# Wave attention's similarities, values and output projection placed in the interleaved stream, and the clamp of the squared norms as a tensor-tensor maximum

### What does this kernel compute?

```python
def _L1_attn_ref(x, ...):                      # "wave attention", 1024 x 1024 weights for each batch
    Q, K, V = x @ Wq.T + bq, x @ Wk.T + bk, x @ Wv.T + bv
    theta_q, theta_k = Q * inv_w + phase_bias, K * inv_w + phase_bias
    sim = cos(theta_q) @ cos(theta_k).T + sin(theta_q) @ sin(theta_k).T
    weights = softmax(sim / sqrt(HEAD_DIM))
    return (weights @ V) @ Wo.T + bo

def _layer(x, ...):                            # twice: windowed attention (8 heads of 64, window 64), then an MLP
    q, k, v = split(shift_token(x) @ wqkv)
    q = q / clip(norm(q), 1e-12) * qs          # the squared norm is what the kernel clamps, at 1e-24
    k = k / clip(norm(k), 1e-12) * ksc
    ...

x = x + L0_attn(xn) * silu(L0_ffn(xn))         # block 0
xn = layernorm(x)
x = x + L1_attn(xn) * silu(L1_ffn(xn))         # block 1: the two branches both start from xn
```

### Which lines change?

The similarities, the values and the output projection of wave attention become a generator, and the aside is now `itertools.chain(similarities(b), block0(b + 1))`; the last batch's layers, which had an empty aside, get `similarities(B - 1)`. They go by four quarters of 256 queries: four steps with two key tiles each, whose exponentials go to 256 columns of each key tile in `p_att`, then the values of two query tiles. `p_att` is therefore 8 x 256 columns and has a place of its own (`rz`, which block 0 uses for two of its tiles), and `o_tt` and `att_c` lie in `top` and `aa`. All of it uses PSUM banks 6 and 7, those of block 0. `pulls` sets how many steps of the aside are taken at each point: eight in an iteration 0, 8 or 9 and five in the others, where it was four. `finish` and the copies of the new batch (`start`) run between the batches. Separately, the clamp of the squared norms compares with a tile that holds 1e-24 instead of with an immediate number.

```diff
-        r_c = sb("r_c", [P, T])
-        z_c = sb("z_c", [P, T])
+        rz = sb("rz", [P, 2 * T])
+        r_c, z_c = rz[:, 0:T], rz[:, T:2 * T]
+        p_att = rz[:, :].rearrange("p (k n) -> p k n", k=NT)
...
-        out_tt, gate_c, o_tt = as_t(work[:, 0:T]), work[:, T:2 * T], as_t(work[:, 2 * T:3 * T])
-        att_c = work[:, 3 * T:4 * T]
+        out_tt, gate_c = as_t(work[:, 0:T]), work[:, T:2 * T]
+        o_tt, att_c = as_t(top), aa[:, 0:T]
...
-        p_att = big[:, 0:NT * T].rearrange("p (k t) -> p k t", k=NT)
...
+        QUARTER = T // 4
+        SIM_SLOTS = 4 * 7 + 5
+        def pulls(n, place):
+            return (2, 2, 2, 2)[place] if n in (0, 8, 9) else (1, 1, 1, 2)[place]
...
-            def similarities(b, after):
+            def similarities(b):
 
                 pe.wait_ge(trig.sem, trig.at(b, 4))
-                for n in range(2 * NT):
-                    c, kt = n // NT, n % NT
-                    if n == 2:
-                        pe.wait_ge(y_done.sem, y_done.at(b * LAYERS, 0))
-                    if n == NT and after:
-                        finish(b)
-                    if n >= 4:
-                        pe.wait_ge(sim_exp.sem, sim_exp.at(b, n - 3))
-                    for f, (kf, qf) in enumerate([(e_b, e_a), (v_c, k_c)]):
-                        last = mm(ps[:, (n + 2) % 4, :], kf[:, kt * P:(kt + 1) * P], qf[:, c * HALF:(c + 1) * HALF],
-                                  start=(f == 0), stop=(f == 1))
-                    last.then_inc(sim_ps.sem, 1)
-
-            def middle_part(b, aside):
                 pe.wait_ge(va_sb.sem, va_sb.at(b, 1))
-                pe.wait_ge(out_done.sem, out_done.at(b, 0))
-                for m in range(NT):
-                    pe.wait_ge(sim_exp.sem, sim_exp.at(b, NT if m < NT // 2 else 2 * NT))
-                    if m >= 2:
-                        pe.wait_ge(pv_sb.sem, pv_sb.at(b, m - 1))
-                    for kt in range(NT):
-                        last = mm(ps[:, 4 + m % 2, 0:D + 1], p_att[:, kt, m * P:(m + 1) * P], v_att[:, kt, :],
-                                  start=(kt == 0), stop=(kt == NT - 1))
-                    last.then_inc(pv_ps.sem, 1)
-                    next(aside, None)
+                for q in range(4):
+                    for j in range(4):
+                        if j >= 2:
+                            pe.wait_ge(sim_exp.sem, sim_exp.at(b, 4 * q + j - 1))
+                        elif q:
+                            pe.wait_ge(pv_sb.sem, pv_sb.at(b, 2 * q + j - 1))
+                        for kt in (2 * j, 2 * j + 1):
+                            for f, (kf, qf) in enumerate([(e_b, e_a), (v_c, k_c)]):
+                                last = mm(ps[:, 6 + j % 2, kt % 2 * QUARTER:(kt % 2 + 1) * QUARTER], kf[:, kt * P:(kt + 1) * P],
+                                          qf[:, q * QUARTER:(q + 1) * QUARTER], start=(f == 0), stop=(f == 1))
+                        last.then_inc(sim_ps.sem, 1)
+                        yield
+                    yield
+                    for m in range(2):
+                        pe.wait_ge(sim_exp.sem, sim_exp.at(b, 4 * q + 4))
+                        for kt in range(NT):
+                            last = mm(ps[:, 6 + m, 0:D + 1], p_att[:, kt, m * P:(m + 1) * P], v_att[:, kt, :],
+                                      start=(kt == 0), stop=(kt == NT - 1))
+                        last.then_inc(pv_ps.sem, 1)
+                        yield
+                yield
                 pe.wait_ge(pv_sb.sem, pv_sb.at(b, NT))
-                turn8(0, lambda i: o_tt[:, i, :]).then_inc(at_ps.sem, 1)
+                turn8(6, lambda i: o_tt[:, i, :]).then_inc(at_ps.sem, 1)
+                yield
+                yield
                 pe.wait_ge(at_sb.sem, at_sb.at(b, 1))
-                two(4, w("ao"), att_c).then_inc(ao_ps.sem, 1)
+                two(6, w("ao"), att_c).then_inc(ao_ps.sem, 1)
+                yield
+                yield
+                pe.wait_ge(ao_sb.sem, ao_sb.at(b, 1))
...
-                if l == 0:
-                    pe.wait_ge(ao_sb.sem, ao_sb.at(b, 1))
...
-                    next(aside, None)
+                    for _ in range(pulls(n, 0)):
+                        next(aside, None)
...
             def batch(b, aside):
-                middle_part(b, aside)
                 for l in range(LAYERS):
                     layer_part(b * LAYERS + l, b, l, aside)
                 for _ in aside:
                     pass
+                finish(b + 1)
...
-            similarities(0, after=False)
             with pe.Fori(0, B - 1) as b:
-                batch(b, block0(b + 1))
-                similarities(b + 1, after=True)
-            batch(B - 1, iter(()))
-            finish(B)
+                batch(b, itertools.chain(similarities(b), block0(b + 1)))
+            batch(B - 1, similarities(B - 1))
 
...
+            def similarities(b):
+                for q in range(4):
+                    for j in range(4):
+                        yield
+                        act.wait_ge(sim_ps.sem, sim_ps.at(b, 4 * q + j + 1))
+                        fn(p_att[:, 2 * j:2 * j + 2, :], ps[:, 6 + j % 2, :].rearrange("p (k n) -> p k n", k=2), ACT.Exp,
+                           scale=D ** -0.5).then_inc(sim_exp.sem, 1)
+                    for _ in range(3):
+                        yield
+                yield
+                yield
+                act.wait_ge(at_ps.sem, at_ps.at(b, 1))
+                fn(halves(att_c), both(6), ACT.Identity, bias=v("bv")).then_inc(at_sb.sem, 1)
+                yield
+                yield
+                act.wait_ge(ao_ps.sem, ao_ps.at(b, 1))
+                fn(halves(s_att[:, :]), both(6), ACT.Identity, bias=v("bo")).then_inc(ao_sb.sem, 1)
+                yield
...
-            def similarities(b, after):
-                if after:
-                    finish(b)
-                    dve.wait_ge(out_done.sem, out_done.at(b, 0))
+            def start(b):
 
                 dve.wait_ge(y_c.sem, y_c.at(b, 1))
                 nc.vector.tensor_copy(y[:, :], xn1[:, :]).then_inc(y_in.sem, 1)
                 dve.wait_ge(y_in.sem, y_in.at(b, 1))
+                nc.vector.tensor_copy(h_s[0:64, :], y[0:64, :]).then_inc(copied.sem, 1)
                 dve.wait_ge(x_new.sem, x_new.at(b, 1))
                 nc.vector.tensor_copy(x_mid[:, :, :], x_in[:, :, :]).then_inc(x_mid_done.sem, 1)
-
-            def middle_part(b, aside):
-
-                for m in range(NT):
-                    dve.wait_ge(pv_ps.sem, pv_ps.at(b, m + 1))
-                    nc.vector.reciprocal(rden_att[:, m:m + 1], ps[:, 4 + m % 2, D:D + 1]).then_inc(pv_r.sem, 1)
-                    dve.wait_ge(pv_r.sem, pv_r.at(b, m + 1))
-                    ts_(o_tt[:, m, :], ps[:, 4 + m % 2, 0:D], rden_att[:, m:m + 1], None, ALU.mult).then_inc(pv_sb.sem, 1)
-                    next(aside, None)
                 dve.wait_ge(out_sent.sem, out_sent.at(b, 0))
 
+            def similarities(b):
+
+                for q in range(4):
+                    for _ in range(6):
+                        yield
+                    for m in range(2):
+                        i = 2 * q + m
+                        dve.wait_ge(pv_ps.sem, pv_ps.at(b, i + 1))
+                        nc.vector.reciprocal(rden_att[:, i:i + 1], ps[:, 6 + m, D:D + 1]).then_inc(pv_r.sem, 1)
+                        dve.wait_ge(pv_r.sem, pv_r.at(b, i + 1))
+                        ts_(o_tt[:, i, :], ps[:, 6 + m, 0:D], rden_att[:, i:i + 1], None, ALU.mult).then_inc(pv_sb.sem, 1)
+                        if m == 0:
+                            yield
+                for _ in range(5):
+                    yield
+
+                dve.wait_ge(ao_sb.sem, ao_sb.at(b, 1))
...
-                    ts_(ssq[:, i % 2, :], ssq[:, i % 2, :], 1e-24, None, ALU.max).then_inc(sq_cl.sem, 1)
+                    tt(ssq[:, i % 2, :], ssq[:, i % 2, :], least[:, :], ALU.max).then_inc(sq_cl.sem, 1)
...
```

More of the change, by code:

```diff
@@ L14 @@
+import itertools
 from contextlib import ExitStack
@@ L200, in build @@
         h_s = sb("h_s", [P, T])
+        least = sb("least", [P, 2 * HEADS])
         ssq = sb("ssq", [P, 2, 2 * HEADS])
@@ L611, in layer_part @@
                         scores(n - 1)
-                    next(aside, None)
+                    for _ in range(pulls(n, 1)):
+                        next(aside, None)
                     if n >= 2:
                         turn_p(n - 2)
-                    next(aside, None)
+                    for _ in range(pulls(n, 2)):
+                        next(aside, None)
                     if n >= 2:
                         values(n - 2)
-                    next(aside, None)
+                    for _ in range(pulls(n, 3)):
+                        next(aside, None)
                 pe.wait_ge(o_sb.sem, o_sb.at(li, NT))
@@ L870, in shift @@
                 fn(h_s[64:P, 1:T], y[64:P, 0:T - 1], ACT.Copy).then_inc(shifted.sem, 1)
-            def middle_part(b, aside):
```

(45 more changed lines are left out.)

### What does the profiler show before the change?

The page is one execution under the profiler, slowest core; times in us unless marked ns, Lnnn a source line. Parts: engine busy times, 40 slices in busy tenths (PEclk is TensorE's granted clock), DMA queues, the critical chain, the costliest instruction groups (busy, mean ns, idle before and its releaser), DMA issues.

```text
span 3559.9 us, 41142 instructions
## 1 busy us (share of the span) xinstructions
PE 2491.3 (70%) x15664; PEld 1427.7 (40%) x15792; DVE 2020.2 (57%) x3057; ACT 1579.6 (44%) x2379; POOL 875.9 (25%) x420
## 2 busy tenths in 40 slices
PE   3576766867677667766678666786766867668776
PEld 2243344443444434443344433443334433344433
DVE  4238466474755747466563655737466384663564
ACT  3236544373444534445344553435544355443443
POOL 0004141141411314023140322304132041411331
PEclk7688888988889888888898888898888988879887
DMA  1000000100001000000000000000000100101010
GB/s 53 0 27 19 22 17 5 37 17 22 18 2 40 14 25 17 25 19 11 27 14 31 15 19 19 11 31 18 17 22 8 34 15 17 25 5 33 21 30 11
DMA packets 47150, 72.53 MB, mean 20 GB/s; under 512 B 6225, under 2 KB 22993, under 8 KB 46673
## 3 DMA queue, kind: packets, MB, share of 16 engines
q1 hardware_dynamic: 46928, 69.57, 7.4%
HBM read 33.90 MB, written 4.19 MB: 11 GB/s over the span
## 4 chain that ended last, share of the span: by engine, by line
PE 45%; DVE 25%; ACT 15%; issue 13%; POOL 2%; SPq 0%; DMA 0%; POOLq 0%; ACTq 0%; DVEq 0%
PE ps L506 6%; PE ps L346 6%; PE ps L649 5%; ACT big L705 5%; PE ps L622 4%; PE ps L518 3%; DVE big L1266 3%; ACT L705 3%; PE ps L352 3%; PE ps L545 3%; DVE ssq L1270 2%; PE ps L655 2%; PE ps L590 2%; PE ps L546 2%; PE ps L607 2%
## 5 line engine op out<-in xcount | busy, mean ns | idle before, releaser
L705 ACT ACTIVATE big<-ps 128x512 f32<-128x512 f32 x896 | 497.3, 595 | 606.2 <-PE ps L545 252.5
L1389 POOL TENSOR_TENSOR work<-work,big 128x1024 f32<-128x1024 f32 x128 | 300.9, 2351 | 1548.7 <-DVE big L1266 1548.7
L1385 POOL TENSOR_TENSOR work<-work,rden 128x1024 f32<-128x1024 f32 x128 | 248.9, 1945 | 744.9 <-DVE rden L1289 744.9
L1262 DVE TENSOR_TENSOR work<-ps,rotary_tables 128x1024 f32<-128x1024 f32 x128 | 155.7, 1216 | 316.9 <-ACT big L705 316.8
L1393 POOL TENSOR_TENSOR work<-work,rn 128x1024 f32<-128x1024 f32 x128 | 265.9, 2077 | 162.2 <-ACT rn L705 162.2
L607 PE MATMUL ps<-layer_w,h_s 128*128 128x512 f32 x256 | 158.4, 704 | 208.3 <-ACT big L705 208.3
L1287 DVE TENSOR_REDUCE den<-work 128x8 f32<-128x1024 f32 x128 | 155.6, 1216 | 210.1 <-ACT work L705 209.1
L590 PE MATMUL ps<-big,v_shift 128*64 128x64 f32 x2048 | 178.2, 250 | 136.3 <-ACT big L705 136.3
L590 PEld LDWEIGHTS ps<-big,v_shift 128*64 128x64 f32 x2048 | 161.8, 163 | 170.7 <-issue 170.7
L346 PE MATMUL ps<-z_c,front_w 128*128 128x512 f32 x256 | 155.1, 737 | 84.1 <-DVE z_c L1073 54.6
L649 PE MATMUL ps<-big,mlp_w 128*128 128x512 f32 (+1 forms) x384 | 193.6, 656 | 0.0
(11 more groups left out here) (213 smaller groups left out, 4950.1 us busy)
## 6 DMA issues: line engine op xcount, KB each, us to landing
v_shift<-v_win SPq DMA_DIRECT2D x240, 128.0 KB, 2.3
mlp_w<-in_mlps SPq DMA_DIRECT2D x16, 533.0 KB, 5.2
layer_w<-in_layers SPq DMA_DIRECT2D x32, 256.0 KB, 3.8
layer_w<-in_layers SPq DMA_DIRECT2D x16, 512.0 KB, 4.9
x_in<-in_x SPq DMA_DIRECT2D x8, 512.0 KB, 4.7
out<-work SPq DMA_DIRECT2D x8, 512.0 KB, 3.7
big<-in_table SPq DMA_DIRECT2D x1, 2048.0 KB, 9.9
front_w<-in_front SPq DMA_DIRECT2D x1, 1408.0 KB, 5.7
```

The lines of the kernel that those rows point to most:

```text
L705: return nc.scalar.activation(out, in_, func, **more)
L1385: add(p, p, each(rden[:, i % 2, :], P), ALU.mult).then_inc(p_norm.sem, 1)
L1389: add(rot[:, i % 2, :], rot[:, i % 2, :], rot_sin, ALU.add).then_inc(rot_sum.sem, 1)
```

### How fast was the old version?

| what | value |
|---|---|
| measured, median of 3 (lowest to highest) | 3549.72 us (3546.94 to 3556.27) |
| profiled execution: its own time, its span | 3561.71 us, 3559.9 us |
| busy: TensorE, VectorE, ScalarE, GpSimd | 2491.3, 2020.2, 1579.6, 875.9 us (70, 57, 44, 25% of the span) |
| mean granted clock of TensorE | 0.856 of full speed |
| chain of work that ended last | TensorE 45%, VectorE 25%, ScalarE 15%, issue 13%, GpSimd 2% |
| of it, similarities (L506) and values (L518) | 6% and 3% |
| clamp of the squared norms (L1272), 128x16 | 128 times, 1335 ns each, 170.9 us |

### What was predicted before the run?

Between batches the kernel was taken to be bound by TensorE. About 50 us from emptying the gaps (46 - 35 - 5 = 6 us, eight times) and 90 us from the clamp sum to 140 us: 3410 us, between 3320 and 3510.

### What happened to the run time?

New time over old: 1.0161, so slower.

The changed kernel takes 3609.75 us (median of 4 runs, 3600.18 to 3622.24), the kernel before 3552.99 us beside it: a ratio of 1.0161, with a 95% interval of 1.0122 to 1.0199. It is slower by 1.6%, where a gain of 4% was forecast. The span of the profiled execution grew from 3559.9 to 3608.7 us.

What follows compares the result with a forecast made beforehand.

Steps and rivals of the forecast that it cites:

- The gap keeps about 9 us.: Between batches: only the output chain and three copies stay, about 9 us, so some 46 us leave each of eight gaps.
- The clamp takes 1.29 us and will take 0.16, for 90 us.: Clamp of squared norms on VectorE beside block 0: the tensor-tensor form saves 0.7 us for each of 128 tiles, 90 us.
- Of 50 us of TensorE the layers absorb 15 and pay 35.: Layer 0, first six iterations: about 50 us of moved TensorE work, 2.5 us of room each, 35 us come back as time.
- Block 0 loses its eight steps in the gap, for 5 us.: Block 0 loses the eight steps it had in the gap between batches, a cost of some 5 us.
- The strongest way to slower, 3620 us, is that nothing of the 50 us is absorbed.: Layers: waiting aside steps push the windowed chain back, a batch pays 9 us, the clamp gains nothing; chance of slower 0.04.
- The sum.: Whole kernel: 6 us net for each of eight batches, about 50 us, plus 90 us from the clamp, 140 us.

### Why the forecast of 3410 us was wrong

**What was measured, and its main cause.** The change took 3609.75 us where 3410 were forecast, and the kernel before 3552.99. The move of wave attention out of the gap between batches was worth nothing because the layers took it back, and the kernel became slower because the weights for the next layer now land too late. For one batch from its end to the next one's, the time grew from 430.1 to 440.3 us (431.7 to 440.3 on average): the gap shrank by 38.3 us and the two layers grew by 48.5 us. Of the gap of 18.7 us some 7 us are TensorE waiting for the landing of `layer_w`, whose load stands in SyncE's queue behind the waits of the output. With that load issued ahead of these waits the kernel took 3556 us, 54 less, and stood 0.3% above the kernel before (ratio 1.0027, interval 1.0011 to 1.0043) instead of 1.6%. So this one order in a queue made most of the slowdown. Of the some 200 us between forecast and result it is not the largest part, though: an estimate from the means over all batches of the two profiled executions gives 90 us to a gain from the clamp that didn't come, some 60 to the gap (the late weights and a chain 3 us longer than forecast), some 55 to block 0, and takes off some 15 for wave attention, which cost a little less than forecast.

**"The gap keeps about 9 us."** Missed: 18.7 us. The forecast counted the output chain and three copies, the work that was seen in the gap. It didn't ask which transfers had been hidden by the work that was taken away. With the load moved up, the gap is 11.8 us, so the chain itself was undersized by some 3 us and the landing left out; the last wait is then ScalarE's copy of `h_s`, with a table load of 1.28 us ahead of it.

**"The clamp takes 1.29 us and will take 0.16, for 90 us."** Missed, twice. First, the tensor-tensor took 1.31 us in the median too. The tensor-tensor of 0.16 us from which its price was taken ran in the gap, where GpSimd was idle (busy 0.00 us there by the window), while the clamp always ran beside GpSimd. The 1.3 us are no cost of the operation, they are a wait: by the timelines of both kernels the clamp ends 0.03 us after GpSimd's sum of the rotated halves in each of its 128 tiles (0.029 to 0.040 us, worked out from the ends of the two instructions; in one tile of the changed kernel they end at 1109.74 and 1109.71 us). The profile counts that wait as busy time of VectorE. A maximum by a reduction with a single input, in the kernel before with nothing else changed, didn't wait and took 0.186 us.
The Trainium skill, "SBUF — State Buffer", section "Who interferes with whom", says that a VectorE instruction in a 2-port mode contends with GpSimd, and that one with two SBUF inputs contends with a GpSimd instruction that reads SBUF; whichever is first keeps the port for its whole length. The traces agree, if the tensor-scalar runs in such a mode: GpSimd's sum starts 0.77 to 1.09 us ahead of the clamp in every tile, and the tensor-scalar takes 1.30 us, the tensor-tensor with two SBUF inputs 1.31 us, the one-input reduction 0.186 us.
Second, the time freed was mostly not on the path. With the one-input clamp alone the kernel before took 3540.7 us beside 3547.0 (ratio 0.9974, interval 0.9957 to 0.9991), although the clamp's time had fallen by 147 us. Beside block 0, much of the wait for the port went to other operations of block 0: a product of two 128x1024 tensors rose from 1.21 to 2.25 us in the median, and VectorE's busy time fell by only 80 us. In the profiled executions the last batch's layers, which have no block 0, became faster by 9.2 and 7.3 us, and the batches with block 0 by 0.4 us on average (431.7 to 431.3).

**"Of 50 us of TensorE the layers absorb 15 and pay 35."** Near in size, with the parts off: in the last batch, without block 0, layer 0 grew from 141.1 to 174.0 us, by 32.9. But TensorE's busy time in it grew by 41.9 us (100.75 to 142.64) and not 50, and its idle time shrank by 9.0 us and not 15; two errors of nearly the same size cancel. The mechanism, too little room in an iteration, is only part of it. With three quarters of the similarities' and seven eighths of the values' matmuls left out and every step kept, the layer took 157.0 us, 17.0 less and still 15.9 more than without wave attention. Of these 15.9 us TensorE was idle for 4.5: the steps cost by their waits also.

**"Block 0 loses its eight steps in the gap, for 5 us."** Missed: the layers grew by 48.5 us in all, so beside 32.9 for wave attention block 0 costs about 15.6 us more (48.5 - 32.9, if wave attention costs the same beside block 0). Layer 1 alone grew by 24.8 us, with no step of wave attention in it. Since wave attention's 33 steps come first, layer 0 now takes 36 of TensorE's 95 steps of block 0 where it took 50, and layer 1 takes 59 where it took 37 (counted in the programs). So the step that failed is this: the forecast counted eight steps that lose their place in the gap, and not the 14 more that move from layer 0 to layer 1. What part is the number of steps in an iteration and what part is which step meets which point stays open. Moving eight of block 0's steps into the layers in the kernel before cost 31.5 us a batch there and made it 3736 us, a ratio of 1.052 (1.0489 to 1.0550), although the work of the eight steps is 12 us by the busy times of all engines. So where the steps fall can cost more than the work they hold.

**"The strongest way to slower, 3620 us, is that nothing of the 50 us is absorbed."** The time came near, by luck: the way was another. Wave attention cost the layers 32.9 us and not 50; the late weights, which the forecast didn't count (7 us a gap), and block 0 (15.6 us instead of 5) took the place of that loss.

**The sum.** Forecast, per batch: 46 - 35 - 5 = 6 us gained, and 90 us from the clamp. Measured in the batch above: 38.3 - 32.9 - 15.6, which is 10.2 us lost, and nothing from the clamp. With both the early weights and the one-input clamp, the changed kernel took 3514.7 us, a ratio of 0.9917 (0.9886 to 0.9947): with these two repairs the kernel gains 0.8%, a fifth of what was forecast.

### What carries over to other kernels?

When a stage is taken out of a gap, list the transfers whose latency it covered, and look where their issues stand in the queue; a load behind an unrelated wait becomes the gap. Before a short operation with an odd duration is priced, compare its end with the ends on the other engines: if the two coincide every time, the duration is likely a wait; here another operation with two inputs kept it, and one with a single input lost it but handed much of it to other operations. Take the price of an operation from a stretch where the other engines do what they do beside it. Interleaving work into a stream that is already filled cost here both matmul time and waits, and it shifts every later step of the aside; measure the layer that receives no new work too.

### What did the runs show of the hardware?

A wait of VectorE for the port that it shares with GpSimd stands inside the instruction's busy time: 1.3 us for a maximum over 16 columns that a reduction with one input does in 0.186 us. A gap with little for TensorE to do also lowers its clock: over the changed kernel's gap, with TensorE busy 1.97 of 18.7 us, the granted clock was 0.55 of full speed, and the two first matmul instructions after it took 2.05 us together, where those after the filled gap of the kernel before (granted clock 0.94) took 1.10 us: the lower of its two levels, 1.2 instead of 2.4 GHz. With the early weights the gap was 11.8 us, the clock in it 0.57, and the two still took 2.05 us.
